# Sampled softmax loss on one core: masks in the accumulating form, another order of the engines, ids in two halves

## What was changed

Five things change together.

1. VectorE's masks. `make_mask` compares a float32 copy of the sample row, `sample_f`, with the label, and the instruction also puts out the count of hits (`accum_out`), which nothing reads. The mask is then 1 where it hits, not 1e9. ScalarE makes `sample_f` with one copy at its start; its own masks drop the bias `ln_big`, so they are 1 too.
2. The scale. `xT` and the bias rows are scaled by 2 to the power of -30 as they leave PSUM, and the reduce multiplies by 2 to the power of 30 behind the mask's addition.
3. The order on TensorE, ScalarE and VectorE: tables say behind which tile a group of x is transposed, raised and lowered, and behind which tile a mask is made.
4. The dots of tiles 0 to 11 are two batches (8 and 4 tiles) behind the loop, and six entries of `SCORED_BEHIND_LABELS` are one lower.
5. `id_cols` comes in two halves of 64 partitions, one issued by SP, one by ScalarE; VectorE waits for both.

```diff
-SCORED_BEHIND_LABELS = (7, 8, 8, 9, 10, 10, 11, 11, 12, 13, 13, 14, 14, 15, 16, 16)
+SCORED_BEHIND_LABELS = (7, 8, 8, 9, 9, 10, 11, 11, 11, 12, 13, 13, 14, 14, 15, 16)
-T_GROUPS = [(0, 4), (4, 8), (8, 12), (12, 13), (13, 14), (14, 15), (15, 16)]
+T_GROUPS = [(0, 8), (8, 12), (12, 13), (13, 14), (14, 15), (15, 16)]
@@ SP
-            sp.dma_start(id_cols[:, :], ids).then_inc(ids_in, 16)
+            sp.dma_start(id_cols[0:P // 2, :], ids[0:P // 2, :]).then_inc(ids_in, 16)
@@ TensorE
+            turned_behind = {1: (2,), 2: (3,), 3: (4,), 6: (5,), 8: (6, 7), 10: (8,)}
             for t in range(TILES):
-                if t % 2 == 0 and 2 <= t < TILES - 2:
-                    turn_x(group_of(t + 2))
                 pe.wait_ge(xT_ok, group_of(t) + 1)
                 score(t)
-                if t == 0:
-                    turn_x(group_of(2))
+                for g in turned_behind.get(t, ()):
+                    turn_x(g)
@@ ScalarE
+            act.dma_start(id_cols[P // 2:, :], ids[P // 2:, :]).then_inc(ids_in, 16)
-                nc.scalar.activation(masks[:, t, :], masks[:, t, :], ACT.Exp, bias=ln_big[:, 0:1],
-                                     scale=-256.0).then_inc(act_mask, 1)
+                nc.scalar.activation(masks[:, t, :], masks[:, t, :], ACT.Exp, scale=-256.0).then_inc(act_mask, 1)
-                nc.scalar.mul(xT[0:EMBED, x_cols(g)], psum[0:EMBED, x_bank(g), 0:n], -1.0).then_inc(x_high_ok, 1)
+                nc.scalar.mul(xT[0:EMBED, x_cols(g)], psum[0:EMBED, x_bank(g), 0:n], -SHRINK).then_inc(x_high_ok, 1)
             act.wait_ge(row_in, 16)
+            nc.scalar.copy(sample_f[:, :], sample_ids[:, :]).then_inc(sample_f_ok, 1)
             act.wait_ge(labels_ok, 1)
-            between = {0: (square, 8), 1: (hit, 8), 3: (square, 10), 4: (hit, 10), 6: (square, 12), 7: (hit, 12),
-                       9: (square, 14), 10: (hit, 14)}
+            hit_behind = {0: 8, 4: 10, 7: 12, 12: 14}
+            raised_behind = {0: 3, 2: 4, 4: 5, 6: 6, 8: 7, 9: 8}
+            squared_behind = {1: 10, 5: 12, 9: 14}
             for t in range(TILES):
                 exps(t)
-                if t % 2 == 0 and t + 4 < TILES:
-                    raise_x(group_of(t + 4))
-                if t in between:
-                    make, u = between[t]
-                    make(u)
+                if t in hit_behind:
+                    hit(hit_behind[t])
+                if t in raised_behind:
+                    raise_x(raised_behind[t])
+                if t in squared_behind:
+                    square(squared_behind[t])
@@ VectorE
-                V.tensor_scalar(masks[:, t, :], sample_ids[:, :], label[:, t:t + 1], -NEG_INF, ALU.is_equal,
-                                ALU.mult).then_inc(dve_mask, 1)
+                V.tensor_scalar(masks[:, t, :], sample_f[:, :], label[:, t:t + 1], None, ALU.is_equal, ALU.add,
+                                accum_out=hits[:, t:t + 1]).then_inc(dve_mask, 1)
-            V.memset(ln_big[:, :], math.log(-NEG_INF))
-            dve.wait_ge(ids_in, 16)
+            dve.wait_ge(ids_in, 32)
-                                       scale=1.0, scalar=3e38, op0=ALU.add, op1=ALU.min,
+                                       scale=1.0 / SHRINK, scalar=3e38, op0=ALU.add, op1=ALU.min,
+            masked_behind = {1: DVE_MASKS[3], 4: DVE_MASKS[4], 7: DVE_MASKS[5], 9: DVE_MASKS[6], 12: DVE_MASKS[7]}
+            lowered_behind = {0: 2, 1: 3, 4: 4, 5: 5, 7: 6, 9: 7, 11: 8}
             for t in range(TILES):
                 mask_and_reduce(t)
-                if t == 0:
-                    lower_x(group_of(2))
-                if t % 2 and t + 3 < TILES:
-                    lower_x(group_of(t + 3))
-                if masks_made < len(DVE_MASKS) and t % 2:
-                    make_mask(DVE_MASKS[masks_made])
-                    masks_made += 1
-                if t in (10, 12, 14):
-                    dot((t - 10) // 2)
+                if t == 1:
+                    make_mask(masked_behind[t])
+                if t in lowered_behind:
+                    lower_x(lowered_behind[t])
+                if t > 1 and t in masked_behind:
+                    make_mask(masked_behind[t])
+            for k in range(BATCHES):
+                dot(k)
-            dve.wait_ge(dot_ok, BATCHED // 4)
+            dve.wait_ge(dot_ok, BATCHES)
```

More of the change, by code:

```diff
@@ L17 @@
 TILES = BATCH // P
-NEG_INF = -1e9
 BANK = 512
@@ L22 @@
 CORR = SAMPLE_TILES + TILES
+SHRINK = 2.0 ** -30
 SPREAD = P * (CORR + TILES)
@@ L29 @@
 SCORED_BEHIND_X = (0, 0, 0, 0, 0, 0, 1, 1, 1, 2, 2, 3, 4, 5, 5, 6)
-SCORED_BEHIND_LABELS = (7, 8, 8, 9, 10, 10, 11, 11, 12, 13, 13, 14, 14, 15, 16, 16)
+SCORED_BEHIND_LABELS = (7, 8, 8, 9, 9, 10, 11, 11, 11, 12, 13, 13, 14, 14, 15, 16)
 BATCHED = 12
-T_GROUPS = [(0, 4), (4, 8), (8, 12), (12, 13), (13, 14), (14, 15), (15, 16)]
+T_GROUPS = [(0, 8), (8, 12), (12, 13), (13, 14), (14, 15), (15, 16)]
+BATCHES = 2
 SQRT_HALF = 0.70710677
@@ L79, in log_uniform_loss @@
         ident = sb("ident", [P, P])
-        ln_big = sb("ln_big", [P, 1])
+        sample_f = sb("sample_f", [P, SAMPLES])
         w_rows = sb("w_rows", [P, SAMPLE_TILES, TWICE + 1])
@@ L122, in log_uniform_loss @@
         sums = sb("sums", [P, TILES])
+        hits = sb("hits", [P, TILES])
         log_sums = sb("log_sums", [P, TILES])
@@ L185, in log_uniform_loss @@
         logits_ok = sem("logits_ok")
+        sample_f_ok = sem("sample_f_ok")
         act_square = sem("act_square")
@@ L351, in _ @@
             raise_w(0)
-            hit(1)
             act.wait_ge(tries_ok, 1)
             nc.scalar.activation(exp_tries[:, :], tries[:, :], ACT.Exp, scale=-1.0).then_inc(exp_tries_ok, 1)
+            hit(1)
             raise_w(1)
@@ L361, in _ @@
             act.wait_ge(b_turned, 2)
-            nc.scalar.copy(b_parts[0:2, 0:BANK], psum[0:2, 4, :]).then_inc(b_low_ok, 1)
+            nc.scalar.mul(b_parts[0:2, 0:BANK], psum[0:2, 4, :], SHRINK).then_inc(b_low_ok, 1)
             square(5)
@@ L366, in _ @@
             act.wait_ge(b_turned, QUARTERS)
-            nc.scalar.copy(b_parts[0:2, BANK:], psum[0:2, 5, :]).then_inc(b_high_ok, 1)
+            nc.scalar.mul(b_parts[0:2, BANK:], psum[0:2, 5, :], SHRINK).then_inc(b_high_ok, 1)
             raise_x(1)
             hit(5)
+            square(8)
             raise_x(2)
-            between = {0: (square, 8), 1: (hit, 8), 3: (square, 10), 4: (hit, 10), 6: (square, 12), 7: (hit, 12),
-                       9: (square, 14), 10: (hit, 14)}
+            hit_behind = {0: 8, 4: 10, 7: 12, 12: 14}
+            raised_behind = {0: 3, 2: 4, 4: 5, 6: 6, 8: 7, 9: 8}
+            squared_behind = {1: 10, 5: 12, 9: 14}
             for t in range(TILES):
                 exps(t)
-                if t % 2 == 0 and t + 4 < TILES:
-                    raise_x(group_of(t + 4))
-                if t in between:
-                    make, u = between[t]
-                    make(u)
+                if t in hit_behind:
[4 more added lines that the diff above has]
+                    square(squared_behind[t])
             act.wait_ge(exp_ok, TILES)
@@ L419, in lower_x @@
                 n = x_cols(g).stop - x_cols(g).start
-                V.scalar_tensor_tensor(xT[EMBED:, x_cols(g)], psum[0:EMBED, x_bank(g), 0:n], -1.0,
+                V.scalar_tensor_tensor(xT[EMBED:, x_cols(g)], psum[0:EMBED, x_bank(g), 0:n], -SHRINK,
                                        xT[0:EMBED, x_cols(g)].bitcast(f32), ALU.mult, ALU.subtract).then_inc(xT_ok, 1)
@@ L493, in _ @@
             lower_w(2)
-            dve.wait_ge(row_in, 16)
+            dve.wait_ge(sample_f_ok, 1)
             make_mask(DVE_MASKS[0])
-            make_mask(DVE_MASKS[1])
             split_b(3, 4)
@@ L499, in _ @@
             lower_x(0)
+            make_mask(DVE_MASKS[1])
+            lower_x(1)
             make_mask(DVE_MASKS[2])
-            lower_x(1)
-            make_mask(DVE_MASKS[3])
             def mask_and_reduce(t):
@@ L526, in dot @@
                 V.tensor_reduce(dots[:, a:b], prod[:, a:b, :], mybir.AxisListType.X, ALU.add).then_inc(dot_ok, 1)
-            masks_made = 4
             dve.wait_ge(pool_consts_ok, 1)
+            masked_behind = {1: DVE_MASKS[3], 4: DVE_MASKS[4], 7: DVE_MASKS[5], 9: DVE_MASKS[6], 12: DVE_MASKS[7]}
+            lowered_behind = {0: 2, 1: 3, 4: 4, 5: 5, 7: 6, 9: 7, 11: 8}
             for t in range(TILES):
                 mask_and_reduce(t)
-                if t == 0:
-                    lower_x(group_of(2))
-                if t % 2 and t + 3 < TILES:
-                    lower_x(group_of(t + 3))
-                if masks_made < len(DVE_MASKS) and t % 2:
-                    make_mask(DVE_MASKS[masks_made])
-                    masks_made += 1
-                if t in (10, 12, 14):
-                    dot((t - 10) // 2)
+                if t == 1:
[6 more added lines that the diff above has]
+                dot(k)
             dve.wait_ge(log_sums_ok, 1)
@@ L545, in _ @@
```

(4 more changed lines are left out.)

## The computation

```python
inputs = front_emb[movie_id[:, 0]]           # 2048 x 64
labels = target_movie_id[:, 0]
true_logits = sum(inputs * after_emb[labels], -1) + after_bias[labels]
sampled_logits = einsum('bd,sd->bs', inputs, after_emb[sampled_ids]) + after_bias[sampled_ids]
true_logits -= log(expected_count(labels))   # 1024 samples, vocabulary of 125000
sampled_logits -= log(expected_count(sampled_ids))
hits = sampled_ids[None, :] == labels[:, None]
sampled_logits = where(hits, sampled_logits - 1e9, sampled_logits)
logits = concatenate([true_logits[:, None], sampled_logits], 1)
loss = logsumexp(logits, 1) - logits[:, 0]   # 2048 values
```

## Where the time went without the edit

| | us |
|---|---|
| median of three runs | 60.92 |
| the profiled execution | 60.89 |
| its span in the trace | 59.0 |
| VectorE busy | 44.8 (76%) |
| ScalarE busy | 42.1 (71%) |
| GpSimd busy | 39.9 (68%) |
| TensorE busy | 34.3 (58%) |
| DMA engines, what they moved | 2.17 MB, 37 GB/s on average |

### Profiler output for the unedited kernel

How to read it: one execution, slowest core, us unless ns; L and a number is a source line. 1 busy time by engine, 2 the same in 40 slices (tenths; PEclk the granted TensorE clock), 3 DMA queues, 4 the chain that set the end, 5 groups by cost and what they waited for, 6 DMA issues and landing times.

```text
span 59.0 us, 603 instructions
## 1 busy us (share of the span) xinstructions
PE 34.3 (58%) x137; PEld 23.0 (39%) x137; DVE 44.8 (76%) x129; ACT 42.1 (71%) x69; POOL 39.9 (68%) x48
## 2 busy tenths in 40 slices
PE   0000084989759395997995969696989595000000
PEld 0000053627426254873772556364745481000000
DVE  3699888868678938995897997994999994490830
ACT  5305997389968092999979979999999949209020
POOL 4067677777767777767777776777777677776000
PEclk9999999999999999999999999999999999995555
DMA  0572112212001011000011101001211101111100
GB/s 0 164 197 53 45 45 64 64 50 50 22 22 22 22 29 38 22 22 22 22 26 39 24 22 28 23 23 23 45 32 24 23 23 32 35 23 23 23 0 6
DMA packets 1715, 2.17 MB, mean 37 GB/s; under 512 B 944, under 2 KB 944, under 8 KB 1712
## 3 DMA queue, kind: packets, MB, share of 16 engines
q0 software_dynamic: 1280, 1.59, 11.9%
q1 hardware_dynamic: 432, 0.55, 3.4%
HBM read 2.13 MB, written 0.01 MB: 36 GB/s over the span
## 4 chain that ended last, share of the span: by engine, by line
POOL 30%; ACT 27%; issue 13%; DMA 11%; DVE 9%; PE 4%; POOLq 2%; DVEq 0%
ACT psum L343 15%; POOL w_rows L224 13%; POOL x_rows L224 9%; POOL t_rows L224 8%; ACT masks L324 5%; DMA t_rows<-after,rows 4%; DMA x_rows<-front,rows 4%; DVE psum L510 4%; ACT masks L329 4%; DMA id_cols<-ids 3%; DVE masks L400 3%; ACT xT L339 2%; POOLq L60 2%; PE psum L293 1%; PE psum L295 1%
## 5 line engine op out<-in xcount | busy, mean ns | idle before, releaser
L343 ACT ACTIVATE psum<-psum,lowest 128x1024 f32<-128x1024 f32 x16 | 17.2, 1076 | 4.0 <-DVE lowest L510 3.9
L510 DVE CUSTOM_DVE_ANT_0 psum<-psum,masks 128x1024 f32<-128x1024 f32 x16 | 19.5, 1232 | 0.6 <-PE psum L295 0.6
L224 POOL DMA_INDIRECT x_rows<-front,rows x16 | 16.0, 1003 | 4.9 <-issue 4.6
L224 POOL DMA_INDIRECT t_rows<-after,rows x16 | 15.3, 956 | 4.9 <-issue 4.3
L293 PE MATMUL psum<-wT_high,xT 128*128 128x512 f32 x32 | 13.7, 428 | 3.7 <-ACT psum L343 3.7
L295 PE MATMUL psum<-b_parts,ones 128*128 128x512 f32 x32 | 12.7, 396 | 0.0
L294 PE MATMUL psum<-wT_low,xT 128*128 128x512 f32 x32 | 12.6, 394 | 0.0
L324 ACT ACTIVATE masks<-sample_ids,neg_label 128x1024 f32<-128x1024 int32 x8 | 9.2, 1145 | 3.1 <-DMA sample_ids<-sample_row 3.1
L224 POOL DMA_INDIRECT w_rows<-after_twice,rows x8 | 7.7, 965 | 4.0 <-issue 2.1
L329 ACT ACTIVATE masks<-masks,ln_big 128x1024 f32<-128x1024 f32 x8 | 9.2, 1146 | 0.0
L293 PEld LDWEIGHTS psum<-wT_high,xT 128*128 128x128 f32 x32 | 6.0, 188 | 7.4 <-issue 6.6
(11 more groups left out here) (79 smaller groups left out, 31.6 us busy)
## 6 DMA issues: line engine op xcount, KB each, us to landing
sample_ids<-sample_row SPq DMA_DIRECT2D x1, 512.0 KB, 3.9
x_rows<-front,rows POOLq DMA_INDIRECT x16, 2.4
t_rows<-after,rows POOLq DMA_INDIRECT x16, 2.4
w_rows<-after_twice,rows POOLq DMA_INDIRECT x8, 2.5
id_cols<-ids SPq DMA_DIRECT2D x1, 20.0 KB, 1.8
out<-loss SPq DMA_DIRECT2D x1, 8.0 KB, 1.4
```

The costliest lines, as they stand in the source:

```text
L224: return pool.indirect_dma_start(dst, None, table, bass.IndirectOffsetOnAxis(ap=rows[:, col:col + 1], axis=0))
L343: nc.scalar.activation(logits(t), logits(t), ACT.Exp, bias=lowest[:, t:t + 1], scale=-1.0, accum_out=sums[:, t:t + 1]).then_inc(exp_ok, 1)
L510: V.tensor_tensor_reduce(out=logits(t), in0=logits(t), in1=masks[:, t, :], scale=1.0, scalar=3e38, op0=ALU.add, op1=ALU.min, accum_out=low ...
```

## Forecast, written ahead of the run

GpSimd's queue of 40 gathers was taken to bound the kernel, VectorE's path ending just ahead. 60.89 less 1.15 (masks) less 0.15 (ids), all else 0, gave 59.6 us, range 59.1 to 60.7.

## Measured

Run time went down by 1.2%.

The changed kernel takes 60.16 us (median of 4 runs, 60.1 to 60.33) against 60.92 (4 runs here, 60.68 to 61.2); the ratio is 0.988 with a 95% interval of 0.983 to 0.9925. It is faster by 1.2%, or 0.76 us where 1.3 were forecast (59.6). The time lies in the range (59.1 to 60.7), but only because the range was drawn over rivals 3 and 4: the forecast's own spread, 59.3 to 59.8, misses it. One of the two terms of the sum came out as predicted, the other with the wrong sign.

The account below looks back on a forecast made before the run.

Parts of the forecast that it names:

- rivals 3 and 4: GpSimd's 1.15 us gather excess stays, 60.7 us, 10%; the ids come 0.3 us later, 60.0 us, 10%.
- the forecast's own spread: Whole kernel: ids gain of -0.4 to 0 and gather excess of 1.1 to 1.2 give 59.3 to 59.8 us.
- the two terms of the sum: Undisturbed gathers on GpSimd, -1.15 us, and the split ids transfer at the start, -0.15 us.
- The bound: GpSimd's queue of 40 gathers never runs dry and sets the end; VectorE's path ends just ahead of it.
- -1.15 for the masks: Seven GpSimd gathers beside VectorE's masks run long; the new mask form removes that excess, -1.15 us.
- VectorE's cost: The eight new-form masks take VectorE 1.2 us each for 0.67, +4.2 us in all.
- VectorE off the path: `base` starts at 51.3, needed by about 53.4, 2.1 us in hand, so VectorE's added work costs 0 us.
- The step: The new order cuts VectorE's waits in the loop to 1.5 us in place of 4.9, by replay.
- the 53.4 that I had as the limit: Latest start of `base` on VectorE for base, gap and three dots to finish when the last rows land at 54.5.
- ScalarE's copy and GpSimd's waits at nothing: The 1.05 us copy hides in two ScalarE gaps, 0 us; scores come at least 2 us before GpSimd's gathers, 0 us.
- -0.15 for the ids: Two half transfers on two queues bring the ids earlier, moving all 40 gathers by -0.15 us; loss bounded at 0.3.
- Rival 4: At the start, the ids come 0.3 us later, giving 60.0 us; chance 10%.

Follow-up runs that it names:

- h: Kernel before with only the accumulating mask form, old order, one ids transfer, and the sample-row broadcast issued after the ids landed: 60.14 us.
- c: Kernel before with only the accumulating mask form and what it needs (parts 1 and 2), old order, one ids transfer: 59.69 us, again 59.78.
- d: Changed kernel with one ids transfer and VectorE's masks back in the old compare-and-multiply form; copy, scale and new order kept: 61.95 us.
- a: Changed kernel with `id_cols` in one transfer of 128 rows from SP again: 60.2 us, run again 59.91.
- b: Kernel before with only `id_cols` split into two halves on SP's and ScalarE's queues: 61.35 us.
- g: Changed kernel with one ids transfer and SP issuing the sample-row broadcast only after the ids landed: 59.67 us.
- i: Changed kernel, ids still in two halves on two queues, SP issuing the broadcast only after both landed: 60.15 us.

## Afterwards

### Where the prediction was right and where not

- **The bound: right.** Every kernel's time follows the first gather and the excess of the gathers; in h a wait for a score is added, and in c VectorE's path ends level with the gathers.
- **-1.15 for the masks: right.** Measured 1.13 from the first gather to the last, and 1.18 by the table (57.46 less 56.28); c, the form alone, gives 1.11 and 1.12 by the table. The nearest row, the accumulating reduce beside gathers, told it. The rule cited of the Trainium skill, SBUF — State Buffer, Who interferes with whom, on the form that writes out its accumulator agrees: 8 masks of 1.28 us, no gather beside them over 0.96. Its other half, that whoever is first has the ports for the whole instruction, fits the six masks of d inside which a gather starts, but for the 0.13 us. It does not fit the seven gathers that start within 0.04 us behind such an instruction and lose nothing, of which the pair of the earlier trace rows at 24.16 and 24.18 is one; no run explains them.
- **VectorE's cost: right in size.** 1.28 with 0.08 for the accumulator, 1.20 to 1.32 from start to start; I took 1.2.
- **VectorE off the path: right, with less room than said.** `base` at 52.44, or 51.85 in a, where the first gather is as in my sum; forecast 51.3. The first reduce starts at 20.41, for which I had 19.8; in a it is at 19.79 (20.14 in the second trace), so it moved with the late ids and not by the masks. The 0.55 that is left comes behind it: from the first reduce to `base` 32.0 or 32.1 in place of 31.5. The size was nearly right, but the reason was in part wrong. I had the waits shrink because TensorE's transposes stand one to three tiles earlier and `raise_x` ahead of the squares. In the diff only groups 7 and 8 are transposed earlier, by one tile, groups 2, 3, 5 and 6 stand one later, and `raise_x` stood ahead of the squares before. The runs show what does it: in c, with the old order, the wait for ScalarE in front of `lower_x` falls from 3.3 to 1.4, in d, with the new order and the fast masks, only to 2.4, and with both it is 1.1. So the slower masks fill time in which VectorE used to wait. The step (the reordering must remove 3 us of waits) was too pessimistic: without it VectorE just keeps up, `base` at 53.50 against the 53.4 that I had as the limit.
- **ScalarE's copy and GpSimd's waits at nothing: right.** The logarithm of the counts, at 11.61 before, starts at 12.10, later by the 0.49 of the ids; in a, whose first gather is 0.12 earlier, it starts at 11.50. So the copy of 1.04 us is absorbed: in a the gap of 0.66 is gone and that of 0.65 is 0.42. The hits became a little cheaper, which I had at 0: 1.05 us each without the bias in place of 1.15. All gaps between gathers of the changed kernel are 0.30 or 0.31.
- **-0.15 for the ids: wrong in sign.** It is +0.48 in the profile, +0.43 in b's median and +0.48 between the medians of g (59.67) and i (60.15), beyond my bound of 0.3 for a loss. Between a and the changed kernel the medians differ by -0.04 and +0.32 only, since more than half of a's runs are the late kind. I scaled the landing by rows and bytes from two rows, 20 KB at 1.8 and 8 KB at 1.4, both of 128 partitions, and took the only danger to be the broadcast. The runs show the danger in the half transfer itself: 0.17 more to issue, 0.2 to 0.5 more to land (0.7 in b). The Trainium skill's rule, DMA: Bandwidth & Descriptors, Issuing engines are not separate DMA queues, bounds the gain (an estimate of 0.19 from it and the issue time of 0.38) and says nothing of a loss; here there was no gain. Rival 4 (60.0, ids 0.3 later) is what happened, with more than its 0.3.

Open: why a transfer of 64 partitions takes 0.55 to issue, and the broadcast behind it 0.56; what makes the late runs of a late, since none of them was traced; and which part of the new form frees the gathers.

### What to carry to other kernels

When one engine works through a queue of equal instructions at a fixed beat, take the time of the last less the first, divide by their number, and look at every one that is longer than the beat: here seven of 40 held 1.1 us, while the busy shares pointed at VectorE. A slower form of an instruction can be the faster one if it does not hold up the engine that sets the end. A small transfer on which everything waits should go out first, alone and whole; here splitting it cost 0.5 us, and issuing a large one on the other queue at the same moment 2.0. And when an experiment is traced once, compare the traced run with the median of its kernel: a's and d's traces are not of typical runs.

### What the runs showed of the hardware

- VectorE's compare in the old form (0.75 us for 1024 columns), started 0.16 us or more before an indirect gather and still running when it starts, lengthens the gather by the rest of itself less 0.12 or 0.13 us (d); a product of two SBUF tiles, started 0.11 and 0.18 before, does the same (0.39 us of 0.69 in d). Started 0.01 to 0.04 before the gather, neither costs it anything (seven cases in before, a, b and h). The accumulating compare (1.28 us) and the accumulating reduce with one input in PSUM (1.23 us) did so in no trace.
- An old mask itself can come out longer beside a gather that was already lengthened: 0.98 us at 18.61 in d, 0.89 at 18.43 before; the others that are shown singly took 0.74 to 0.79.
- ScalarE's exponential of 1024 columns took 1.15 us with its bias read from a tile and 1.05 without.
- An indirect gather of 128 rows holds GpSimd for 0.94 us, and the next starts 0.30 us later, whatever the row's length (64, 65 or 129 floats); the first one of an execution took 1.10.
- A transfer to 64 partitions of 160 bytes took 0.54 to 0.57 us to issue and 2.0 to 2.5 to land, one to 128 partitions 0.38 and 1.6 to 1.9, or 3.8 with a 512 KB broadcast issued at the same moment on the other queue.
